# Attention inputs: fp32r halves for the projections, rests kept in PSUM, and parts of queries and keys stored once per batch

### What is the reference?

```python
def _layernorm(x, axis=-1, eps=1e-05):
    m = jnp.mean(x, axis=axis, keepdims=True)
    v = jnp.var(x, axis=axis, keepdims=True)
    return (x - m) / jnp.sqrt(v + eps)

def _L0_attn_ref(x, Wq, Wk, Wv, Wo):       # x is the layer norm of the stage's input
    H = 16
    B, T, _ = x.shape
    q = (x @ Wq).reshape(B, T, H, 16)
    k = (x @ Wk).reshape(B, T, H, 16)
    v = (x @ Wv).reshape(B, T, H, 16)
    scores = jnp.einsum('bthd,bshd->bhts', q, k)
    ...
    return out @ Wo
```

### What was edited?

The weights and the transposed input are split into two fp32r halves (high on ScalarE; low on VectorE for the input, on GpSimd for the weights), and each f32 product becomes three fp32r products. The scaling of the layer norm moves from VectorE to GpSimd, two chunks ahead. The rest after the first part stays in its PSUM bank: VectorE subtracts in place, ScalarE takes the second part from it, and VectorE's second subtraction writes the third part in bf16. The parts of two chunks, one batch, are kept side by side in SBUF in two buffers, and stored in rows of 2 KB after the second chunk's. The loops over chunk pairs are written out.

```diff
+        xnT_hi = sb("xnT_hi", [P, 2, KD, CH], R32)
+        xnT_lo = sb("xnT_lo", [P, 2, KD, CH], R32)
-        rest = sb("rest", [P, 2, 2, CH])
-        parts = sb("parts", [P, TQ, 3, CH], BF16)
+        parts = sb("parts", [P, 2, TQ, 3, 2 * CH], BF16)
...
+        def part_of(c, m, r):
+
+            return parts[:, c // 2 % 2, m, r, c % 2 * CH:(c % 2 + 1) * CH]
...
-            def split(c, m):
-                base = c * TQ * 3 + 3 * m
+            def low_half(c, par, k):
+                dve.wait_ge(s_hi, c * KD + k + 1)
+                if not (isinstance(c, int) and c <= 1):
+                    dve.wait_ge(s_v, 2 * (c - 1))
+                dve.tensor_tensor(xnT_lo[:, par, k, :], half[:, k, :], xnT_hi[:, par, k, :], ALU.subtract).then_inc(s_lo, 1)
+
+            def rest_of(c, par, m):
                 dve.wait_ge(s_p1, c * TQ + m + 1)
-                dve.tensor_tensor(rest[:, m % 2, 0, :], qk[:, m, :], parts[:, m, 0, :], ALU.subtract).then_inc(chain, 1)
-                dve.wait_ge(chain, base + 1)
-                dve.tensor_copy(parts[:, m, 1, :], rest[:, m % 2, 0, :]).then_inc(chain, 1)
-                dve.wait_ge(chain, base + 2)
-                dve.tensor_tensor(rest[:, m % 2, 1, :], rest[:, m % 2, 0, :], parts[:, m, 1, :], ALU.subtract).then_inc(chain, 1)
-                dve.wait_ge(chain, base + 3)
-                dve.tensor_copy(parts[:, m, 2, :], rest[:, m % 2, 1, :]).then_inc(s_parts, 1)
+                dve.tensor_tensor(qk[:, m, :], qk[:, m, :], part_of(c, m, 0), ALU.subtract).then_inc(s_rest, 1)
+
+            def part3(c, par, m):
+                dve.wait_ge(s_p2, c * TQ + m + 1)
+                dve.tensor_tensor(part_of(c, m, 2), qk[:, m, :], part_of(c, m, 1), ALU.subtract).then_inc(s_parts, 1)
+
+            def chunk(c, par, norm_ahead=True, last=False):
+                rest_of(c, par, 0)
+                rest_of(c, par, 1)
+                part3(c, par, 0)
                 if not last:
+                    for k in range(KD):
+                        low_half(c + 1, 1 - par, k)
+                part3(c, par, 1)
+                rest_of(c, par, 2)
+                if norm_ahead:
+                    norm(c + 2)
+                part3(c, par, 2)
+                rest_of(c, par, 3)
+                part3(c, par, 3)
...
+            def norm_apply(c):
+                wide = lambda v: v.rearrange("p (t a) -> p t a", a=1).broadcast_to([P, CT, D])
+                inverse(c)
+                pool.wait_ge(s_T, c * KD)
+                pool.tensor_tensor(xn[:, :, :], x[:, tiles(c, 0, CT), :], wide(mean_var[:, :, 0]), ALU.subtract).then_inc(s_centred, 1)
+                pool.wait_ge(s_rstd, c + 1)
+                pool.wait_ge(s_centred, c)
+                pool.tensor_tensor(xn[:, :, :], xn[:, :, :], wide(rstd[:, :]), ALU.mult).then_inc(s_xn, 1)
+
+            inverse(0)
+            pool.memset(v_pad[:, :, :, :, :], 1.0).then_inc(s_pads, 1)
+            for n, name in enumerate(("wq", "wk", "wv")):
+                if name == "wv":
+                    norm_apply(1)
+                pool.wait_ge(s_whi, n + 1)
+                pool.tensor_tensor(weight_lo[name][:, :, :], weight[name][:, :, :], weight_hi[name][:, :, :], ALU.subtract).then_inc(s_wlo, 1)
+            with pool.Fori(2, CHUNKS) as c:
+                norm_apply(c)
...
+            def part2(c, par, m):
+                act.wait_ge(s_rest, c * TQ + m + 1)
+                act.activation(part_of(c, m, 1), qk[:, m, :], ACT.Copy).then_inc(s_p2, 1)
...
+            def chunk(c, par, first=False, last=False):
+                part1(c, par, 0)
+                part1(c, par, 1)
+                part2(c, par, 0)
                 if not last:
                     for k in range(KD):
-                        keep_half(c + 1, 1 - par, k)
+                        high_half(c + 1, 1 - par, k)
+                part2(c, par, 1)
+                part1(c, par, 2)
+                part2(c, par, 2)
+                part1(c, par, 3)
+                part2(c, par, 3)
+                if first:
+                    act.wait_ge(s_pads, 1)
+                keep_v(c, par, 0)
                 keep_v(c, par, 1)
...
                 for k in range(KD):
-                    last = pe.matmul(qk[:, m, :], wide[:, k, (m % 2) * P:(m % 2 + 1) * P], xnT[:, par, k, :],
-                                     start=(k == 0), stop=(k == KD - 1))
+                    pe.matmul(qk[:, m, :], weight_lo[name][:, k, cols], xnT_hi[:, par, k, :], start=(k == 0), stop=False)
+                    pe.matmul(qk[:, m, :], weight_hi[name][:, k, cols], xnT_hi[:, par, k, :], start=False, stop=False)
+                for k in range(KD):
+                    last = pe.matmul(qk[:, m, :], weight_hi[name][:, k, cols], xnT_lo[:, par, k, :], start=False, stop=(k == KD - 1))
                 last.then_inc(s_qk, 1)
...
+            def chunk(c, par, first=False, last=False):
+                pe.wait_ge(s_lo, c * KD + KD)
                 for m in range(TQ):
-                    project(c, par, m)
+                    project(c, par, m, first)
+                    if m == 1 and not last:
+                        turn_halves(c + 1)
+                if first:
+                    pe.wait_ge(s_wlo, len(w))
                 project_v(c, par, 0)
-                if not last:
-                    turn_halves(c + 1)
                 project_v(c, par, 1)
...
             def chunk(c, par):
-                here = slice(c * CH, (c + 1) * CH) if isinstance(c, int) else bass.ds(c * CH, CH)
-                for m in range(TQ):
-                    heads = slice((m % 2) * P // DH, (m % 2 + 1) * P // DH)
+                batch = slice(c // 2 * T, (c // 2 + 1) * T)
+                for m in range(TQ if par else 0):
                     sp.wait_ge(s_parts, c * TQ + m + 1)
-                    for part in range(PARTS):
-                        sp.dma_start(qk_parts[m // 2, heads, part * DH:(part + 1) * DH, here], parts[:, m, part, :]).then_inc(s_st[m], 16)
+                    for r in range(PARTS):
+                        here = qk_parts[m // 2, (m % 2) * P // DH:(m % 2 + 1) * P // DH, r * DH:(r + 1) * DH, batch]
+                        sp.dma_start(here, parts[:, c // 2 % 2, m, r, :]).then_inc(s_st[c // 2 % 2][m], 16)
                 sp.wait_ge(s_pad, 2 * c + 2)
                 sp.dma_start(rows[:, tiles(c, 0, CT), :],
```

More of the change, by code:

```diff
@@ L1147, in attention_inputs @@
         xn = sb("xn", [P, CT, D])
-        xnT = sb("xnT", [P, 2, KD, CH])
+        weight_hi = {n: sb(n + "_hi", list(w[n].shape), R32) for n in w}
+        weight_lo = {n: sb(n + "_lo", list(w[n].shape), R32) for n in w}
+        xnT_hi = sb("xnT_hi", [P, 2, KD, CH], R32)
+        xnT_lo = sb("xnT_lo", [P, 2, KD, CH], R32)
         stats = sb("stats", [P, CT, 6])
@@ L1159, in attention_inputs @@
         v_ps = psum("v", [P, 2, 2, D])
-        s_w = sem("weights_here")
+        s_w = {n: sem(f"{n}_here") for n in w}
         s_stat = sem("stats_ready")
@@ L1167, in attention_inputs @@
         s_T = sem("half_transposed")
-        s_Tc = sem("half_kept")
+        s_hi = sem("high_half_kept")
+        s_lo = sem("low_half_kept")
+        s_whi = sem("weights_high_half_ready")
+        s_wlo = sem("weights_low_half_ready")
+        s_centred = sem("centred")
         s_qk = sem("qk_ready")
@@ L1171, in attention_inputs @@
         s_p1 = sem("part1_ready")
-        chain = sem("dve_steps")
+        s_rest = sem("rest_ready")
+        s_p2 = sem("part2_ready")
         s_parts = sem("parts_ready")
@@ L1175, in attention_inputs @@
         s_pads = sem("v_pad_set")
-        s_st = [sem(f"parts_stored_{m}") for m in range(TQ)]
+        s_st = [[sem(f"parts_stored_{m}_{par}") for m in range(TQ)] for par in ("even", "odd")]
         s_vst = [sem("v_stored_even"), sem("v_stored_odd")]
+        def part_of(c, m, r):
+            return parts[:, c // 2 % 2, m, r, c % 2 * CH:(c % 2 + 1) * CH]
         def tiles(c, t, n=1):
@@ L1189, in norm @@
                 last.then_inc(s_stat, 1)
+                if not (isinstance(c, int) and c == 0):
+                    dve.wait_ge(s_xn, c)
                 dve.wait_ge(s_stat, c + 1)
@@ L1196, in norm @@
                 dve.tensor_scalar(var_eps[:, :], mean_var[:, :, 1], EPS, None, ALU.add).then_inc(s_var, 1)
[L1197 to L1202, removed]
@@ L1203, in norm @@
-                last.then_inc(s_xn, 1)
-            def split(c, m):
-                base = c * TQ * 3 + 3 * m
-                dve.wait_ge(s_p1, c * TQ + m + 1)
-                dve.tensor_tensor(rest[:, m % 2, 0, :], qk[:, m, :], parts[:, m, 0, :], ALU.subtract).then_inc(chain, 1)
-                dve.wait_ge(chain, base + 1)
-                dve.tensor_copy(parts[:, m, 1, :], rest[:, m % 2, 0, :]).then_inc(chain, 1)
-                dve.wait_ge(chain, base + 2)
-                dve.tensor_tensor(rest[:, m % 2, 1, :], rest[:, m % 2, 0, :], parts[:, m, 1, :], ALU.subtract).then_inc(chain, 1)
-                dve.wait_ge(chain, base + 3)
```

(103 more changed lines are left out.)

### What did one profiled run look like?

How to read it: one execution, slowest core, us unless ns; L and a number is a source line. 1 busy time by engine, 2 the same in 40 slices (tenths; PEclk the granted TensorE clock), 3 DMA queues, 4 the chain that set the end, 5 groups by cost and what they waited for, 6 DMA issues and landing times. The chain is left out here.

```text
span 2943.1 us, 44702 instructions
## 1 busy us (share of the span) xinstructions
PE 2566.3 (87%) x12888; PEld 1660.0 (56%) x12888; DVE 2070.6 (70%) x4112; ACT 1460.4 (50%) x2742; POOL 771.5 (26%) x734
## 2 busy tenths in 40 slices
PE   6999988599999998699996999976777777599997
PEld 5888855244444443588885777752323233277775
DVE  4656668667777773366664688748888888867775
ACT  3233323166666667133332667645555555356664
POOL 1011000023333333101001122106666666611120
PEclk9999999599999999699998999988988888889999
DMA  4212126422222221211210111110000000011012
GB/s 157 65 51 63 62 72 198 95 67 75 68 70 70 69 73 35 95 62 47 68 59 18 58 58 58 38 31 1 1 0 0 0 0 1 1 58 58 29 58 86
DMA packets 128301, 160.07 MB, mean 54 GB/s; under 512 B 20673, under 2 KB 83073, under 8 KB 127825
## 3 DMA queue, kind: packets, MB, share of 16 engines
q1 hardware_dynamic: 128176, 158.60, 18.2%
HBM read 131.91 MB, written 26.25 MB: 54 GB/s over the span
## 5 line engine op out<-in xcount | busy, mean ns | idle before, releaser
L1676 DVE TENSOR_REDUCE a_max_of<-a_a 128x1 f32<-128x512 f32 (+3 forms) x608 | 382.9, 660 | 135.0 <-PE a_a L1756 80.0
L1604 ACT ACTIVATE a_probs<-a_b 128x512 f32<-128x512 f32 (+3 forms) x768 | 334.8, 498 | 145.8 <-PE a_b L1768 113.8
L2115 POOL TENSOR_TENSOR a_hc<-a_h,a_c_bc 128x512 f32<-128x512 f32 x256 | 324.7, 1272 | 103.0 <-DVE a_h L2032 93.5
L759 DVE SCALAR_TENSOR_TENSOR a_hid<-a_u,a_gelu_b,a_gate_bc 128x512 f32<-128x512 f32 x320 | 237.0, 744 | 123.2 <-ACT a_u L934 98.2
L374 ACT ACTIVATE a_silu<-a_x 128x512 f32<-128x512 f32 x160 | 95.6, 597 | 458.7 <-PE a_x L464 458.7
L2276 PE MATMUL a_y<-a_hc,w_ident 128*128 128x512 f32 x512 | 293.0, 678 | 12.5 <-POOL a_hc L2115 11.6
L233 DVE TENSOR_TENSOR a_prod<-a_silu,a_x 128x512 f32<-128x512 f32 x160 | 110.0, 688 | 234.2 <-PE a_x L470 232.9
L934 ACT ACTIVATE a_u<-a_u,w_f_b 128x512 f32<-128x512 f32 x336 | 220.4, 656 | 105.3 <-PE a_u L1034 103.8
L1752 PE MATMUL a_a<-a_k_stack,a_q_stack 96*128 96x512 bf16 (+3 forms) x768 | 236.0, 346 | 38.1 <-DVE a_k_stack L1723 23.2
L1768 PE MATMUL a_b<-a_q_stack,a_k_stack 99*128 99x512 bf16 (+3 forms) x768 | 199.4, 334 | 12.1 <-ACT a_probs L1604 7.0
L2176 ACT ACTIVATE a_c_bc<-a_c 128x512 f32<-128x512 f32 x128 | 76.3, 596 | 249.4 <-POOL a_hc L2115 173.7
(11 more groups left out here) (246 smaller groups left out, 6125.8 us busy)
## 6 DMA issues: line engine op xcount, KB each, us to landing
a_gate_bc<-gate_rows SPq DMA_DIRECT2D x288, 256.0 KB, 4.4
qk_parts<-a1i_parts SPq DMA_DIRECT2D x96, 128.0 KB
v_rows<-a1i_v_pad SPq DMA_DIRECT2D x8, 1024.0 KB, 5.3
a_v_group<-v_rows SPq DMA_DIRECT2D x16, 512.0 KB, 4.4
a_inv_wide<-den_rows SPq DMA_DIRECT2D x64, 128.0 KB, 2.6
a_q_stack<-qk_parts SPq DMA_DIRECT2D x32, 192.0 KB, 3.0
a_k_stack<-qk_parts SPq DMA_DIRECT2D x96, 64.0 KB, 3.0
a_k_stack<-qk_parts SPq DMA_DIRECT2D x32, 192.0 KB, 3.2
```

Of the source, the lines that this page charges most:

```text
L759: dve.scalar_tensor_tensor(out=out, in0=act_out, scalar=gelu_b1[:, u:u + 1], in1=gate_bc[:, e, :], op0=ALU.subtract, op1=ALU.mult).then_in ...
L1604: act.activation(probs[:, j % 2, h, lo:hi], b_ps[:, n % 3, lo % HALF:(hi - 1) % HALF + 1], ACT.Exp, scale=float(T) ** -0.5).then_inc(s_exp, 1)
L1676: dve.tensor_reduce(max_of[:, lo // HALF, heads[0]:heads[-1] + 1, i], a_ps[:, n % 2, 0:len(heads) * (hi - lo)].rearrange("p (h k) -> p h k ...
L2115: pool.tensor_tensor(hc[:, s % 4, :], h[:, s % 4, :], c_bc[:, (s // 2) % 2, :], ALU.mult).then_inc(s_hc, 1)
```

### How long did it take before?

| What | Value |
|---|---|
| time, median of 3 runs | 2940.07 us |
| the profiled execution's own time | 2944.86 us |
| its span | 2943.1 us |
| granted TensorE clock over the span, share of full speed | 0.937 |
| busy over the span: PE, DVE, ACT, POOL | 2566.3, 2070.6, 1460.4, 771.5 us |
| first instruction of the stage (v_pad set, on GpSimd) | at 399.50 us |
| first projection on TensorE, L1294 | at 408.34 us |
| from 408 to 516 us: PE, DVE, ACT, POOL busy of 108.00 us | 92.48, 90.66, 35.59, 7.04 us |
| the same stretch: DMA share, GB/s | 0.53, 171 |
| one normalizing step of VectorE, L1201, 128x256 | 409 ns, after a wait of 9.0 us in all for rstd (8 chunks) |
| the v_pad store, 1024 KB, from issue to landing | 5.3 us |

### What did the forecast say?

VectorE bounded the steady part before; afterwards no engine needs over 9.5 us a chunk, but the ScalarE-VectorE relay makes it 11 us. Chunks 19 us saved, start 6 lost, end 3 saved: 16 us less, 2924 us, between 2913 and 2934.

### Faster or slower?

About level: a run takes 0.22% less time than it did.

The changed kernel takes 2936.09 us, the median of ten runs (2932.73 to 2942.63); the kernel before, in ten runs beside it, 2942.29 us. The ratio is 0.9978, 95% interval 0.9967 to 0.9988: 6 us less, between 3.5 and 9.7. The forecast of 2924 us, 2913 to 2934, lies too low. The profiled execution after took 2932.74 us, the lowest but one of its ten, and the one before 2944.86 us, above its median.

The account below looks back on a forecast made before the run.

Parts of the forecast that it names:

- 19 from shorter chunks: Steady part of the attention-input stage: a chunk falls from 13.8 to 11 us, about 19 us saved over seven chunks.
- 6 lost at the start: Stage start: GpSimd sets v_pad, splits two weights and scales chunk 1 before TensorE passes two products; 6 us lost.
- 3 gained at the end: Stage end, from VectorE's last cast to attention's first load, 12.3 us while stores drain: 3 us saved.
- Fewer, larger stores may save 3 us there: Draining stores at the stage's end: fewer, larger ones save 3 us, although the last batch's 3 MB come in the last chunk.
- the last batch's 3 MB: Stores at the stage's end: all 3 MB come in the last chunk, a caveat to the 3 us saving.
- the relay between ScalarE and VectorE: Each chunk: products go from ScalarE to VectorE and back twice in fixed order; chunk estimated at 11 us.
- the rival of 15: GpSimd's scaling or the ScalarE-VectorE relay takes 15 us a chunk, kernel 2955 us; chance of slower 0.05.
- the casts: VectorE, each chunk: loses eight casts of 427 ns, 3.4 us.
- the scaling: VectorE, each chunk: loses four scalings of 409 ns, 1.6 us.
- the wait for rstd: VectorE, each chunk: loses its wait for rstd, 1.1 us.

### Why was the prediction wrong?

The forecast was 16 us less: 19 from shorter chunks, 6 lost at the start, 3 gained at the end. The measured ratio, 0.9978 (0.9967 to 0.9988), is 6 us less. In the two traces the terms came to 19 us from the chunks, 1 us lost at the start and 7 us lost at the end, so that attention begins 10.7 us sooner; the other 4 us are open, as said below. The end was 10 us too good in the forecast and the start 5 us too bad. With the end alone put right the sum would have been 19 - 6 - 7 = 6 us, the measured difference, but by luck.

**The main cause.** The shorter chunks brought what was forecast, and the stage's end gave 7 us of it back. The stores of query and key parts use half of the DMA engines, at about 200 GB/s whatever the row, and after the change they are what the end waits for. In the drain, from VectorE's last instruction to attention's first load, when no engine computes, the share of the DMA engines was 0.54 at 187 GB/s with rows of 1 KB and 0.52 to 0.53 at 203 GB/s with rows of 2 KB. With only the order of the weights' columns changed, so that a store's target is 16 groups of rows in place of 8, the share was 1.00 at 331 GB/s, the drain fell from 19.1 to 11.3 us, and the time was 2928.34 us, ratio 0.9957 (0.9941 to 0.9973); with each chunk's stores sent after it as well, 2925.66 us, ratio 0.9943 (0.9930 to 0.9956). The Trainium skill states this rule in DMA: Bandwidth & Descriptors, section "Why a DMA increments its semaphore by 16 and not by 1": a DMA runs on the largest number of engines up to 16 that divides the size of the slowest dimension on both sides. The store has 8 heads against 128 partitions, 16 groups after the permutation, and the traces agree with 8 and 16 engines: a share of 0.52 before the columns were permuted, 1.00 after.

**The step that failed: "Fewer, larger stores may save 3 us there".** The drain cost 7.3 us more, 19.1 in place of 11.8 us, so this term was off by 10 us and had the wrong sign. Two things make it up. Storing the whole batch in its second chunk is 3.0 us of it: with the stores alone put back to each chunk the drain was 16.1 us. The other 4.3 us are the difference that is left, and they fit the shorter chunk itself: in that same run a chunk's stores took 11.1 us, and the chunk 10.9, so the stores fall behind where before they had 13.6 us. The trace of before held the hint: a share of 0.54 at 187 GB/s from 518 to 522 us, in which nothing else ran. The prediction took the drain as a matter of how many stores and how large. It named the last batch's 3 MB, but put no price on them (at 203 GB/s they take some 15 us), and never asked what rate a store reaches and why.

**The chunk: right in size, by a path that was named only in part.** It was forecast at 11 us, because of the relay between ScalarE and VectorE and not because of one engine. It measured 10.92 us against 13.64, with VectorE busy 15.45 of 20 us, ScalarE 11.32 and TensorE 17.38, and it was the same 10.9 us when the stores ran on all DMA engines, so stores don't set it. Seven chunks give 19.0 us. But the trace shows a longer loop than that relay, and GpSimd is in it:

```profile
472.10 1.09 PE L1335 MATMUL a1i_half<-w_ident,a1i_xn 128*128 128x128 f32 x8 [1.43 <-POOL a1i_xn L1264]
...
478.05 1.01 POOL L1255 TENSOR_TENSOR a1i_rstd<-a1i_var_eps,w_minus_half 128x4 f32<-128x4 f32 x1 [6.00 <-DVE a1i_var_eps L1209]
479.03 1.90 POOL L1261 TENSOR_TENSOR a1i_xn<-x,a1i_mean_var 128x1024 f32<-128x1024 f32 x1
...
481.07 1.89 POOL L1264 TENSOR_TENSOR a1i_xn<-a1i_xn,a1i_rstd 128x1024 f32<-128x1024 f32 x1
...
483.02 1.09 PE L1335 MATMUL a1i_half<-w_ident,a1i_xn 128*128 128x128 f32 x8 [1.46 <-POOL a1i_xn L1264]
```

One turn runs from transposes to transposes, 472.10 to 483.02 us, which is the 10.92 us of a chunk. ScalarE copies the high halves from 472.79 us. VectorE subtracts the low halves from 473.42 us and then, without a pause, makes a third part, a rest and the statistics of a later chunk, until 477.97 us. GpSimd, which has waited 6.0 us for them, takes from 478.05 to 482.96 us for the inverse and two scaling steps, and TensorE has waited 1.46 us for it. The forecast gave GpSimd's 4.9 us no place in its 11 us, only in the rival of 15, so that 11 came out is in part luck. That this loop sets the chunk is read from the trace; no run shortens it.

**What earned it.** The rest of the change, and not fp32r. With the projections back in f32 the kernel took 2933.46 us, ratio 0.9973 (0.9960 to 0.9986), with chunks of 11.31 us and attention's first load at 518.26 us, against 10.92 and 518.23 us with the fp32r halves. So the halves shorten the chunk by 0.4 us, but neither the first load nor the time shows it. Within the rest, VectorE's lighter work was needed: 18.01 of 20 us busy is 12.3 us a chunk, more than the chunk took afterwards. How much of it the casts, the scaling, the wait for rstd or the second parts buffer brought, no run shows.

**The start: right in kind, too large.** It was to lose 6 us before TensorE can go past the first two products. The first projection comes 3.2 us later, at 411.49 in place of 408.34 us, and the third product 4.5 us later, at 418.36 in place of 413.89 us. But VectorE ends 17.9 us sooner, 1.1 us less than seven chunks give, so most of this was made good before the end, and about 1 us is lost.

**What stays open.** Attention's first load comes 10.7 us sooner, but the median time falls by 6 to 7 us, with 9.7 us as the far end of the interval. Attention itself gives nothing back: from its first matmul to the start of its last one on the probabilities it took 634.5 and 630.9 us in two traces of the changed kernel, 636.0 before. From there to the end of the program, which the change does not touch, eight traces of all kernels range from 1765.9 to 1776.1 us, so single traces differ by more than the 4 us in question. The times of runs go with TensorE's mean granted clock: of 34 runs of the kernel before on one chip the shortest, 2932.78 us, had 0.940, and the longest, 2953.51 us, 0.929. With a single trace of the kernel before, from a run 2.6 us above the median of its ten, it can't be settled whether that trace's stage was slow or the rest gives the time back.

### What carries over to other kernels?

Before shortening the work ahead of a stage's stores, work out from the trace what rate those stores reach when nothing else runs, and compare the share of the DMA engines: half of it can mean that half of the engines take part, and then longer rows and fewer DMAs help little (187 to 203 GB/s here). Look at the outer dimension of both sides of the DMA first; permuting weight columns on the host made 8 groups into 16 here, and brought about as much again as the whole change. Stores gathered until the last chunk stand in line at the end (3.5 us here with half of the engines, 1.1 with all): what is ready earlier should leave earlier. And when no engine is full, follow one loop of waits from a step to its next turn; the engine with the least work can lie on it.

### What did the runs show of the hardware?

One VectorE scaling at the start took nine times as long beside a GpSimd memset. The answers of the trace after for the one scaling left on VectorE (shortest, median and longest in ns), and for GpSimd at that time:

```profile
L1243 DVE TENSOR_SCALAR a1i_xn<-x,a1i_mean_var,a1i_rstd x4: 400/871/3571, 402.6 to 407.7; 128x256 f32<-128x256 f32 x4
```

```profile
402.49 3.51 POOL L1267 MEMSET a1i_v_pad<- 128x4096 f32 x1
402.58 5.48 DVE L1243 TENSOR_SCALAR a1i_xn<-x,a1i_mean_var,a1i_rstd 128x256 f32<-128x256 f32 x4 [1.12 <-POOL a1i_rstd L1255]
```

The four scalings took 5.48 us, one of them 3.571 us, about as long as the memset's 3.51. In the kernel before the memset ran earlier, from 399.50 to 403.01 us, and the scalings took 1.38 us. There another small VectorE step ended with the memset, at 403.03 us, after 1.52 us; in the trace after, clear of the memset, it took 0.17 us:

```profile
401.51 1.52 DVE L1196 TENSOR_SCALAR a1i_var_eps<-a1i_mean_var 128x4 f32<-128x4 f32 x1
```

The statistics beside the same memset were not slower: four took 1.41 us, as in the trace after, where they ran ahead of the memset. The Trainium skill, SBUF — State Buffer, section "SBUF: two separate sides", has VectorE in some modes and GpSimd share a pair of ports that one of them holds for a whole instruction; the trace agrees, at 3.571 us in place of 0.400, though it does not show in which mode a step runs. The scalings ended at 408.06 in place of 405.54 us, which is 2.5 of the 3.2 us by which the first projection came later.
